# Routing rows of the first four groups: their load and bn_stats put at the end of the node-and-edge stage

### Which function is being tuned?

```python
x = x + gnn(layernorm(x), edge_attr_3, edge_attr_8, edge_index)   # out[dst] += message(src, edge) @ lin
h = layernorm(x)
probs = softmax(h @ gate_w + gate_b)          # (20000, 8)
idx = argmax(probs); prb = probs[idx]
pos = rank of the row among the rows of its expert; kept = pos < C     # C = 3125
x = x + (relu(h @ w1[idx] + b1[idx]) @ w2[idx] + b2[idx]) * (prb * kept)
```

### What was edited?

The four slots' loads are issued at the end of the first block's SyncE program, after the last chunk is stored, and their bn_stats are taken by VectorE after its last group of messages, into a table of their own (`early_stats`, 16 tiles of 6 numbers). Routing copies this table into `stats` with one instruction and then goes on with group 4.

```diff
--- before.py
+++ after.py
@@ -126,6 +126,36 @@
                 out, bass.IndirectOffsetOnAxis(self.upd_row[:, GT * g + t:GT * g + t + 1].bitcast(U32), 0),
                 rows[:, t, :], None, bounds_check=ROWS + 2 * GR - 1, compute_op=ALU.add,
             ).then_inc(scattered[g % 2], 16)
+
+
+class Early:
+
+
+    U = 4
+
+    def __init__(self, ctx, nc, x1, shared, writes):
+        self.writes = writes
+        self.rows = shared[:].rearrange("p (g t d) -> p g t d", t=GT, d=D)
+        self.x1_v = x1[:ROWS].rearrange("(g t p) c -> g p t c", t=GT, p=P)
+        self.stats = ctx.enter_context(nc.sbuf_tensor("early_stats", [P, self.U * GT, 6], F32))
+        self.rows_in = [ctx.enter_context(nc.semaphore(f"rows_in{g}")) for g in range(self.U)]
+        self.stats_ready = ctx.enter_context(nc.semaphore("stats_ready"))
+        self.spare = ctx.enter_context(nc.semaphore("r_spare_sp"))
+
+    def load(self, sp, g):
+        if g % self.U == 0:
+            needed = sp.value_load(self.writes.of_rows[0:1, g + self.U - 1:g + self.U], min_val=64,
+                                   max_val=32 * EG + 64)
+            for h in range(2):
+                sp.wait_ge(self.writes.scattered[h], needed)
+                sp.sem_inc(self.spare, 1)
+        sp.dma_start(self.rows[:, g % self.U], self.x1_v[g]).then_inc(self.rows_in[g % self.U], 16)
+
+    def statistics(self, nc, v, g, stats):
+        v.wait_ge(self.rows_in[g % self.U], 16 * (g // self.U + 1))
+        for t in range(GT):
+            ins = nc.vector.bn_stats(stats[:, GT * g + t], self.rows[:, g % self.U, t])
+        return ins
 
 
 class Constants:
@@ -163,7 +193,7 @@
         return self.tiles[name]
 
 
-def edge_and_node_block(nc, io, x1, shared, writes, constants):
+def edge_and_node_block(nc, io, x1, shared, writes, constants, early):
     CT = 8
     NC = NT // CT
     RING = 6
@@ -406,6 +436,8 @@
                 next_receivers(g)
             constants.wait(sp)
             sp.wait_ge(writes_in, 16)
+            for g in range(early.U):
+                early.load(sp, g)
 
         @block.gpsimd
         def _(pool):
@@ -857,12 +889,13 @@
                     overlapping_writes()
                 if g == 2:
                     writes_of_rows()
-
-
-def routing_block(nc, io, x1, shared, writes, idx_row, put_row, first_block, first_wide, weights, constants, gathers):
-
-
-    U = 4
+            for g in range(early.U):
+                early.statistics(nc, v, g, early.stats)
+
+
+def routing_block(nc, io, x1, shared, writes, early, idx_row, put_row, first_block, first_wide, weights, constants, gathers):
+
+    U = early.U
     V = 16
     Q = 2
     KT = NT // V
@@ -880,6 +913,7 @@
         def sem(name):
             return ctx.enter_context(nc.semaphore(name))
 
+        rows, rows_in, stats_ready = early.rows, early.rows_in, early.stats_ready
         stats = sb("stats", [P, NT, 6])
         half_gap = sb("half_gap", [P, CC])
         square = sb("square", [P, CC])
@@ -952,7 +986,6 @@
         slot_code = sb("slot_code", [P, NST], I32)
         empty = sb("empty", [P, NST])
 
-        rows = shared[:].rearrange("p (g t d) -> p g t d", t=GT, d=D)
         with ExitStack() as of_load:
             def load_sb(name, shape, dt=F32):
                 return of_load.enter_context(nc.sbuf_tensor(name, shape, dt))
@@ -977,11 +1010,8 @@
 
         step_dve = sem("step_dve")
         step_pool = sem("step_pool")
-        rows_in = [sem(f"rows_in{g}") for g in range(U)]
-        spare_sp = sem("r_spare_sp")
         mean_ready = sem("mean_ready")
         mean_summed = sem("mean_summed")
-        stats_ready = sem("stats_ready")
         coef_ready = sem("r_coef_ready")
         shift_ready = sem("shift_ready")
         in_code_act = sem("in_code_act")
@@ -1012,23 +1042,14 @@
         stats_placed = sem("stats_placed")
         sg_cleared = sem("sg_cleared")
 
-        x1_v = x1[:ROWS].rearrange("(g t p) c -> g p t c", t=GT, p=P)
-
         block = ctx.enter_context(nc.Block())
 
         @block.sync
         def _(sp):
-            for g in range(NG):
-                if g >= U:
-                    sp.wait_ge(turned, g - U + 1)
-                    sp.wait_ge(stats_ready, g - U + 1)
-                if g % U == 0:
-                    needed = sp.value_load(writes.of_rows[0:1, g + U - 1:g + U], min_val=64,
-                                           max_val=32 * EG + 64)
-                    for h in range(2):
-                        sp.wait_ge(writes.scattered[h], needed)
-                        sp.sem_inc(spare_sp, 1)
-                sp.dma_start(rows[:, g % U], x1_v[g]).then_inc(rows_in[g % U], 16)
+            for g in range(U, NG):
+                sp.wait_ge(turned, g - U + 1)
+                sp.wait_ge(stats_ready, g - U + 1)
+                early.load(sp, g)
             weights.load(sp, 0)
             weights.load_b2(sp)
             sp.dma_start(put_trash[:], io["put_trash"]).then_inc(trash_in, 16)
@@ -1221,12 +1242,6 @@
             tt, ts, stt, red = (nc.vector.tensor_tensor, nc.vector.tensor_scalar,
                                 nc.vector.scalar_tensor_tensor, nc.vector.tensor_reduce)
 
-            def statistics(g):
-                v.wait_ge(rows_in[g % U], 16 * (g // U + 1))
-                for t in range(GT):
-                    ins = nc.vector.bn_stats(stats[:, GT * g + t], rows[:, g % U, t])
-                ins.then_inc(stats_ready, 1)
-
             def turned_half(g):
                 v.wait_ge(xt_act, g + 1)
                 if g >= 2:
@@ -1234,6 +1249,7 @@
                 tt(xt_lo[g % 2][:], ps_t[g % 2], xt_hi[g % 2][:].bitcast(F32), ALU.subtract).then_inc(xt_dve, 1)
 
             nc.vector.memset(mean_of[:], 1 / D).then_inc(mean_ready, 1)
+            nc.vector.tensor_copy(stats[:, :U * GT], early.stats[:]).then_inc(stats_ready, U)
             nc.vector.tensor_copy(before[:], before_f[:])
             nc.vector.tensor_copy(iota_q[:], iota[:, :NST].unsqueeze(2).broadcast_to([P, NST, Q]))
             nc.vector.tensor_copy(code_b[:], code[:])
@@ -1244,10 +1260,9 @@
                           ALU.subtract))
             chain.link(nc.vector.tensor_copy(gate_parts[:, :, 0], centred[:]))
             tt(gate_parts[:, :, 1], centred[:], gate_parts[:, :, 0].bitcast(F32), ALU.subtract).then_inc(gate_ready, 1)
-            statistics(0)
             for g in range(NG):
-                if g + 1 < NG:
-                    statistics(g + 1)
+                if U <= g + 1 < NG:
+                    early.statistics(nc, v, g + 1, stats).then_inc(stats_ready, 1)
                 turned_half(g)
 
             def over_experts(x):
@@ -1823,7 +1838,8 @@
         constants = Constants(ctx, nc, io)
         shared = ctx.enter_context(nc.sbuf_tensor("shared", [P, 4 * GT * D], F32))
         writes = Writes(ctx, nc)
-        edge_and_node_block(nc, io, out, shared, writes, constants)
+        early = Early(ctx, nc, out, shared, writes)
+        edge_and_node_block(nc, io, out, shared, writes, constants, early)
 
         idx_row = table("idx_row", [P, NST + 2 * BT, 2])
         put_row = table("put_row", [P, BT + NST])
@@ -1831,7 +1847,7 @@
         first_wide = table("first_wide", [1, NEXP])
         weights = Weights(ctx, nc, io)
         gathers = Gathers(ctx, nc, io, out)
-        routing_block(nc, io, out, shared, writes, idx_row, put_row, first_block, first_wide, weights, constants, gathers)
+        routing_block(nc, io, out, shared, writes, early, idx_row, put_row, first_block, first_wide, weights, constants, gathers)
         expert_block(nc, io, out, idx_row, put_row, first_block, first_wide, weights, constants, gathers)
```

### What did one profiled run look like?

The page is one execution under the profiler, slowest core; times in us unless marked ns, Lnnn a source line. Parts: engine busy times, 40 slices in busy tenths (PEclk is TensorE's granted clock), DMA queues, the critical chain, the costliest instruction groups (busy, mean ns, idle before and its releaser), DMA issues.

```text
span 1425.3 us, 26819 instructions
## 1 busy us (share of the span) xinstructions
PE 1223.5 (86%) x7869; PEld 1071.9 (75%) x7870; DVE 1007.7 (71%) x2163; ACT 955.4 (67%) x2127; POOL 1006.7 (71%) x913
## 2 busy tenths in 40 slices
PE   2477668888799255999999999999999999999995
PEld 0243344555556145999999999999999999999995
DVE  7999997987699894755757555755755575556754
ACT  4788897886476363667767666767666676666673
POOL 7888688875687205767768767777776787778874
PEclk9977776999999687999999999999999999999998
DMA  9789986554777102433433423433422353233333
GB/s 331 232 273 280 279 213 161 70 76 52 207 221 236 49 10 92 105 45 49 107 49 56 104 44 45 101 56 48 112 45 45 49 111 48 45 46 55 53 53 41
DMA packets 131810, 153.02 MB, mean 107 GB/s; under 512 B 17218, under 2 KB 118658, under 8 KB 131606
## 3 DMA queue, kind: packets, MB, share of 16 engines
q0 software_dynamic: 51328, 64.07, 28.7%
q1 hardware_dynamic: 58758, 66.60, 14.8%
q10 hardware_dynamic: 21648, 21.49, 4.5%
HBM read 98.30 MB, written 53.81 MB: 107 GB/s over the span
## 4 chain that ended last, share of the span: by engine, by line
PE 56%; issue 2%; ACT 2%; POOL 1%; DMA 1%; DVE 1%; ACTq 0%; POOLq 0%; DVEq 0%
PE f_ps_y L1698 28%; PE f_ps_h L1686 25%; PE f_ps_x L1676 2%; DMA sg<-stat_rows,idx_now 1%; ACT h_hi L1625 0%; ACT y_all L1636 0%; ACT h_all L1626 0%; POOL xg L1431 0%; ACT f_xn L1610 0%; POOL sg L1437 0%; POOL out L1570 0%; DVE y_sum L1793 0%; DVE clean_end L1813 0%; DVE clean_end L1812 0%; ACT f_xn L1587 0%
## 5 line engine op out<-in xcount | busy, mean ns | idle before, releaser
L1625 ACT ACTIVATE h_hi<-f_ps_h,c_b 128x384 fp32r<-128x384 f32 (+1 forms) x416 | 236.5, 569 | 266.2 <-PE f_ps_h L1686 266.2
L1736 DVE TENSOR_TENSOR h_lo<-h_all,h_hi 128x768 fp32r<-128x768 f32 (+1 forms) x208 | 184.1, 885 | 259.6 <-ACT h_all L1626 259.1
L1698 PE MATMUL f_ps_y<-w_hi,h_hi 128*128 128x256 f32 x1136 | 324.9, 286 | 0.0
L1698 PE MATMUL f_ps_y<-w_lo,h_hi 128*128 128x256 f32 x1136 | 321.1, 283 | 0.0
L1698 PE MATMUL f_ps_y<-w_hi,h_lo 128*128 128x256 f32 x1136 | 320.8, 282 | 0.0
L1548 POOL DMA_INDIRECT out<-clean,put_now x156 | 254.7, 1632 | 57.5 <-issue 46.7
L1431 POOL DMA_INDIRECT xg<-out,idx_now x156 | 187.1, 1199 | 131.0 <-issue 122.0
L1686 PE MATMUL f_ps_h<-x_hi,w_hi 128*128 128x384 f32 (+1 forms) x832 | 270.9, 326 | 9.4 <-issue 3.4
L1686 PE MATMUL f_ps_h<-x_hi,w_lo 128*128 128x384 f32 (+1 forms) x832 | 268.4, 323 | 0.0
L1686 PE MATMUL f_ps_h<-x_lo,w_hi 128*128 128x384 f32 (+1 forms) x832 | 268.3, 323 | 0.0
L1626 ACT ACTIVATE h_all<-f_ps_h,c_b 128x384 f32<-128x384 f32 (+1 forms) x416 | 237.7, 571 | 0.0
(11 more groups left out here) (239 smaller groups left out, 2278.7 us busy)
## 6 DMA issues: line engine op xcount, KB each, us to landing
shared<-out SPq DMA_DIRECT2D x40, 512.0 KB, 4.0
w_raw<-in_w SPq DMA_DIRECT2D x16, 1024.0 KB, 5.3
xin<-in_x SPq DMA_DIRECT2D x24, 512.0 KB, 7.1
out<-xin ACTq DMA_DIRECT2D x24, 512.0 KB, 5.2
shared<-in_x SPq DMA_DIRECT2D x16, 512.0 KB, 5.6
out<-shared ACTq DMA_DIRECT2D x16, 512.0 KB, 6.3
dst_row<-in_dst SPq DMA_DIRECT2D x20, 256.0 KB, 4.6
xg<-out,idx_now POOLq DMA_INDIRECT x156
```

The costliest lines, as they stand in the source:

```text
L1625: nc.scalar.activation(h_hi[:, f, :n * P], ps_h[:, f % SLOTS, :n * P], ACT.Relu, bias=b1[:, e, f:f + 1])
L1698: ins = nc.tensor.matmul(ps_y[:, i], x[:, f, i * P:(i + 1) * P], weights[s][:, w], start=i != 1 and f == 0 and n == 0, stop=f == KF - 1 an ...
L1736: tt(h_lo[:, pair, :n * P], h_all[j % 2][:, :, :n * P], h_hi[:, pair, :n * P].bitcast(F32), ALU.subtract).then_inc(h_lo_ready, 1)
```

### What were the times without the change?

| what | value |
|---|---|
| measured | 1420.79 us (1420.51 to 1421.44) |
| profiled execution | 1427.13 us, its span 1425.3 us |
| VectorE's last message of the first block ends | 352.51 us |
| ScalarE's last copy of the first block ends | 363.36 us |
| loads of `shared` from `out` begin (SyncE queue) | 364.58 us |
| first turned low half `xt_lo` starts (VectorE L1234) | 372.87 us, then 2.44 us a group |
| late scatters of GpSimd | 365.05 to 379.01 us |
| first `half_gap` of GpSimd's coefficients | 379.87 us |
| wait of GpSimd before its last `logits`, for ScalarE's `raw_logits` | 0.89 us, until 470.86 us |
| first PE work of the expert block on the chain that ended last | 561.25 us |

### Did it help?

Run time stayed within half a per cent, down by 0.47%.

In a comparison of 20 launches of each kernel the changed one took 1417.95 us (median; 1411.92 to 1420.73) and the kernel before 1421.81 us (1418.78 to 1428.18). The ratio is 0.9953, with a 95% interval of 0.9941 to 0.9966: 0.47% faster, or 6.7 us of 1421.8, between 4.8 and 8.4 us. The two medians differ by less, 3.9 us, and the two means (1422.85 and 1417.09 us) by 5.8 us: single launches of either kernel spread over 9 us, so the direction is clear and the size only to a few microseconds. The time lies in the predicted range. The profiled launch of the changed kernel took 1418.93 us, its span is 1417.1 us.

What follows compares the result with a forecast made beforehand. The prediction took latency at a block's start and then VectorE as the bound, with GpSimd the limit after the change. An argmax 4.7 to 5.3 us earlier, with the chain behind only shifting, gave 1415.7 us, range 1413.6 to 1418.6 us.

Steps and rivals of the forecast that it cites:

- two terms for GpSimd: Routing loop: batch 19 starts no earlier than 461.1 us against 465.60, gaining 4.5 us, plus 0.89 us not waiting for last raw logits.
- VectorE's part: Routing loop: first low half at about 367.6 instead of 372.87 us, so VectorE's loop runs 5.2 to 5.5 us ahead.
- GpSimd's part: Routing loop: GpSimd becomes the limit at 4.33 us a batch; batch 19 gains 4.5 us, plus 0.89 us of logits wait.
- The prediction's way to a loss: First block's end: loads (2 MB) and extra VectorE work collide with scatters and messages, 6 us delay against 5 gained; about 1424 us.

### Why was the prediction right?

The forecast was 1415.7 us against 1420.8 us, a gain of 5.1 us, by an argmax 4.7 to 5.3 us earlier. Measured were 1417.95 us and a ratio of 0.9953 [0.9941, 0.9966], which is 4.8 to 8.4 us, and in the trace an argmax 5.03 us earlier (466.97 against 472.00 us) though routing began 0.57 us later. Counted from routing's start the argmax is 5.6 us earlier in this trace and 5.3 us in a second one, at and just above the upper end that was forecast. The two medians differ by 3.9 us, so the argmax in the traces, and not the time, is what shows the size of the gain.

**The main cause.** The routing block used to begin with a load: VectorE waited 3.91 and TensorE 4.63 us for the first 512 rows, and VectorE another 0.96 us for the second. With the rows already in place at the block's start, the loop of 40 groups runs earlier from its first group. With the loads moved alone and the statistics left in the loop, the kernel took 0.9953 of the time before, and the argmax, which closes this stage, started 103.51 us after routing's start, against 108.27 before and 102.67 to 103.00 with the whole change: 4.8 of 5.3 to 5.6 us. This split rests on one trace of the loads alone.

**The moved work is hidden.** The prediction put the 16 bn_stats behind VectorE's last messages, to end near 358.4 us, before the other engines. They ended at 358.31 us, and ScalarE's last copy of the block at 363.93 us.

**VectorE's lead was sized too small.** The prediction had VectorE's loop 5.2 to 5.5 us ahead, with its first low half (the low part of a turned group) at about 367.6 us, 3.9 us into routing. It started 2.84 us into it, and its last low half was 7.3 us ahead (95.85 against 103.12 us), 6.7 us in a second trace. From TensorE's first transpose to the first low half it was 3.7 us before (369.19 to 372.87) and 2.15 us now (364.99 to 367.14). Before, one group's turn took 1.97 us with a granted clock of 0.50, and VectorE had the second group's statistics in front of the low half, behind a wait of 0.96 us for their rows; now 16 transposes, two groups, took 2.05 us, and no statistics stood there. The second group's low half followed without a wait, so the lead grew from 6.3 to more than 7 us at once. (The prediction's 1.40 us of bn_stats and 1.21 us of low half in a period of 2.44 us add up to more than the period: the rows overlap by 0.09 us at each end.)

**GpSimd as the new limit was right, and it hid that miss.** The prediction reasoned that GpSimd, held by its late scatters until 379 us and then taking 4.33 us a batch of coefficients, could not start batch 19, its last, before 461.1 us. It started at 461.51 us, of which 0.57 us is the later start of the block, with no wait for statistics beside it; and VectorE waited 5.59 us for its logits, where it waited 3.92 us before. The prediction also called GpSimd about level with VectorE, and gave 4.7 to 5.3 us where its own two terms for GpSimd, 4.5 and 0.89 us, add up to 5.4. Measured, these two are 4.66 us (batch 19 at 97.21 against 101.87 us) and 0.94 us, together 5.6, and VectorE was not level: its last logits were ready 2.9 us before the argmax. So the forecast of the stage came out although VectorE's part was too small by 1.2 to 2.1 us, because GpSimd's part, the one that counts, was nearly right. 1.06 us of memsets put on GpSimd moved the argmax by 1.0 to 1.3 us in the changed kernel. In the kernel before GpSimd's last batches waited 0.5 us each for VectorE's statistics, also with those memsets in. The moved statistics, 5.3 us of VectorE's time, bring only 0.5 to 0.8 us for two reasons: VectorE's loop came only 2.0 to 2.5 us further forward, as it now waited 1.25 and 1.51 us for ScalarE's high parts ahead of the first and the third low half, and GpSimd let only part of that lead through to the argmax. One scatter taken off GpSimd in routing made it wait for VectorE again in the changed kernel, but did not bring the argmax forward (102.99 us): VectorE's last low half was 2.0 us later than without that edit, in a run in which TensorE's granted clock was 0.50 after 8.97 us of idle at the end of the longer first block.

**The rest of the chain only shifts, as was forecast.** From the argmax to the first product of the experts it took 77.83 us before and 77.85 us with the change.

**The risk to the first block.** The prediction's way to a loss was that the loads and the scatters collide and delay the end of this block by 6 us. They do meet: between 325 and 330 us the DMA engines' share was 1.07, where it was 0.61 in the kernel before. A delay of 6 us did not come: routing began at 363.28 and 364.30 us in two launches of the changed kernel, against 363.73 in one of the kernel before. A small one is not ruled out. In the first trace the groups of messages kept 11.5 us from one to the next while the loads ran, but the group behind took 12.74 us, with TensorE's granted clock at 0.50 from 334 to 336 us. In all, one of the last three groups took 12.7 to 12.8 us in three of the five traces with the loads moved, and in none of the three without; the clock fell to 0.50 in that group in each of them, twice within 1.3 us of the loads' issue and once 13 us after it. Whether the loads cause this stays open; it would be 1.2 us off the gain.

**What is not accounted for.** 6.7 us by the ratio are 1.1 to 1.4 us more than routing shows, and the 3.9 us between the medians are 1.4 to 1.7 us less. The interval covers 5.3 and 5.6 us. In the expert block TensorE waited 1.4 to 1.5 us for normalised rows in five traces with the change in some form, and 3.4, 1.6 and 4.0 us in three without it. With so few traces that is not shown to be an effect of the change, the less so as 1.6 us stands beside 1.4 and 1.5.

### What carries over to other kernels?

Where a block begins with a load that the block before could have issued, look for the wait behind it: here it was 3.9 us on VectorE and 4.6 us on TensorE, and moving the loads across the barrier brought 4.8 us. Move the load first and look at what else the change moves afterwards. Before crediting work that is taken off the busiest engine, follow each other engine of the loop from its own first start at its own pace: here GpSimd, which started 16 us late and had 4.4 us to spare, capped a lead of 6.7 to 7.3 us at 5.3 to 5.6. And in a kernel whose launches differ by several microseconds in an early stage, count from the start of the stage that was changed.

### What did the runs show of the hardware?

**TensorE's clock at the start of routing.** The stretches of the kernel before at the start of routing (TensorE busy, granted clock, DMA share, GB/s):

```profile
364.00:365.00 1.00, 0.56 (x4) 1.00 0.06 16
...
366.00:367.00 1.00, 0.00 (x0) 0.90 0.89 309
367.00:368.00 1.00, 0.00 (x0) 0.50 0.87 222
...
373.00:374.00 1.00, 1.00 (x5) 0.69 1.13 299
```

and of the changed kernel:

```profile
364.00:365.00 1.00, 0.48 (x5) 1.00 0.00 0
365.00:366.00 1.00, 1.00 (x11) 1.00 0.06 16
366.00:367.00 1.00, 1.00 (x9) 1.00 0.00 0
```

Before, the clock fell to 0.50 (1.2 GHz) while TensorE waited for the first rows, and came back to 2.4 GHz only between 373 and 374 us. Now it stayed at 1.00. In the second trace of the same changed kernel it did fall to 0.50, between 365 and 369 us, though TensorE was busy from 364 us on; it was down for part of routing's first 10 us as well with the loads moved alone, with memsets added on GpSimd and with one scatter moved to the first block. So the earlier start does not keep the clock: it stayed up in one of the five traces with the loads moved. The first low half started 2.84 us into routing in both traces of the changed kernel all the same, and the 0.3 us between their argmaxes are GpSimd's pace and not the clock (4.32 and 4.34 us a batch). The Trainium skill, "TensorE: Matmul & The Clock Gate", section "What's actually happening", says that the throttled state is the default and that activity releases it. It also says that how many matmuls of one kernel run throttled differs from run to run. The traces agree: 2.4 and 1.2 GHz at the same place of two launches of one kernel.

**The first block's length varies by up to 7.4 us from launch to launch.** Routing began at 357.73 to 365.09 us in six traces whose first block had no scatter added. Most of it arises between 223 and 258 us: two groups of messages there took 34.7 to 34.8 us together in three of these traces, 33.1 in one, and 29.5 and 29.1 in the two that began routing earliest, one of each kernel with the memsets. Why is open. Behind that, groups take 10.7 to 11.8 us in most cases and 12.3 to 12.8 us in some.

**The load's price.** In the kernel before, from the issue at 364.58 us to VectorE's first bn_stats the first 512 KB took 4.59 us, beside the late scatters. The Trainium skill, "DMA: Bandwidth & Descriptors", section "Anatomy of one DMA — SWDGE (gpsimd) path", gives a fixed part of about 2.0 us plus the bytes over 436 GB/s for loads issued by GpSimd, which would be an estimate of 3.2 us for this size. This load is issued by SyncE, and the trace has 1.4 us more; the trace decides.
